# Bias rows on all partitions, bias columns by load, group 0's gate biases on VectorE, and a last store from ScalarE's queue

## The diff under test

Seven things change in the head and at the end. The bias rows of the first layer and `W_b` are loaded into all 128 partitions of one tile `rows`, in place of three partitions or one. The bias columns `W_b`, `Q_b` and `K_b` are loaded as columns of 128 values of 4 bytes, in place of products that turn rows into columns. `gate_row` and the products with `ones` go; ScalarE halves the gate row in place. Group 0's gate biases are added by VectorE in PSUM, in two halves (`bias_first_gates`), in place of a product by `spread` in each half. Three warming products run after the gate weights are turned, in place of two. `A` with its column and `C` with its column lie side by side, so that one product and one copy take what two took. The last half of the output is stored from ScalarE's queue; the query and key weights too are loaded from that queue. Besides, the order of the calls in all five programs is another one (not shown, but for the head of TensorE's and VectorE's).

```diff
-            engine.dma_start(rows[0:96:32, k * D:(k + 1) * D], t[name].to_broadcast([3, D])).then_inc(rows_in, 16)
+        def load_rows(engine):
+            for k, name in enumerate(("L0_gnn_b_loop", "L0_gnn_bg_loop", "L1_gnn_W_b")):
+                row = t[name] if k < 2 else t[name].unsqueeze(0)
+                engine.dma_start(rows[:, k * D:(k + 1) * D], row.to_broadcast([128, D])).then_inc(rows_in, 16)
...
-                engine.dma_start(bias_row[:, k * D:(k + 1) * D], t[name].unsqueeze(0)).then_inc(scores_in, 16)
+        def load_columns(engine):
+            engine.dma_start(W_wb[:, D:D + 1], t["L1_gnn_W_b"].unsqueeze(1)).then_inc(column_in, 16)
+            engine.dma_start(W_wb[:, D + 1:D + 2], t["L1_gnn_Q_b"].unsqueeze(1)).then_inc(score_columns_in, 16)
+            engine.dma_start(W_wb[:, D + 2:D + 3], t["L1_gnn_K_b"].unsqueeze(1)).then_inc(score_columns_in, 16)
...
         def sync_program(sp, S):
             load_first_half(sp, S, 1)
-            load_gate_row(sp, 1)
             load_gate_weights(sp)
+            load_value_weights(sp)
             load_x(sp, S, 1)
-            load_score_weights(sp)
+            load_columns(sp)
             load_adj(sp, S, 0)
...
-            store_last(sp, S, 1)
...
+        def fold_rows(act):
+            act.wait_ge(rows_in, 48)
+            nc.scalar.activation(rows[:, 0:D], rows[:, 0:D], ACT.Copy, scale=0.5).then_inc(rows_moved, 1)
...
+        def bias_first_gates(dve, S, half):
+            first = half == 0
+            two = slice(graphs_of(half)[0], graphs_of(half)[-1] + 1)
+            dve.wait_ge(S["hg_first" if first else "hg"], 1)
+            dve.wait_ge(rows_moved, 1)
+            nc.vector.tensor_tensor(hg_view[:, two, :], hg_view[:, two, :], each_graph(gate_rows, 2), ALU.add)\
+                .then_inc(S["biased_first" if first else "biased"], 1)
...
-            nc.vector.tensor_copy(W_wb[:, D:D + 3], b_pv[:, 3 * D:3 * D + 3])
-            nc.vector.tensor_copy(QwT[:, :], b_pv[:, D:2 * D])
-            nc.vector.tensor_copy(KwT[:, :], b_pv[:, 2 * D:3 * D]).then_inc(score_weights_moved, 1)
+            nc.vector.tensor_copy(QKT[:, :], b_pv[:, D:3 * D]).then_inc(score_weights_moved, 1)
...
         def vector_program(dve, S):
             first_statistics(dve, S, 0, half=0)
             first_statistics(dve, S, 0, half=1)
-            fold_gate_rows(dve)
             first_norm(dve, S, 0, half=0)
             first_statistics(dve, S, 1)
             first_norm(dve, S, 0, half=1)
+            fold_turned(dve)
+            fold_gate_row(dve)
+            first_statistics(dve, S, 2)
+            bias_first_gates(dve, S, 0)
+            bias_first_gates(dve, S, 1)
+            gated_values(dve, S, 0, half=0)
             fold_gate_rest(dve)
-            fold_turned(dve)
-            first_statistics(dve, S, 2)
-            gated_values(dve, S, 0, half=0)
             gated_values(dve, S, 0, half=1)
...
-                nc.tensor.matmul(hg_view[:, b, :], graph(h0T[g % 2], b), w_hg[:, :], start=b % 2 == 0, stop=False)
-            pe.wait_ge(folded, 5)
-            b = graphs_of(half)[0]
-            nc.tensor.matmul(hg_view[:, b:b + 2, :], spread[:, :], twice(parts[:, :]), start=False, stop=True)\
-                .then_inc(S["hg_first" if first else "hg"], 1)
+                ins = nc.tensor.matmul(hg_view[:, b, :], graph(h0T[0], b), w_hg[:, :], start=True, stop=True)
+            ins.then_inc(S["hg_first" if first else "hg"], 1)
...
-            for k in range(3):
-                ins = nc.tensor.matmul(b_pv[:, 3 * D + k:3 * D + k + 1], bias_row[:, k * D:(k + 1) * D], ones[:, 0:1],
-                                       start=True, stop=True)
...
-            nc.tensor.matmul(b_pv[:, 4 * D:5 * D], ones[:, :], rows[0:1, 0:D], start=True, stop=True)
...
-            nc.tensor.matmul(b_pv[:, 2 * D:3 * D], ones[:, :], bias_row[:, 0:D], start=True, stop=True)\
...
         def tensor_program(pe, S):
             turn_gate_weights(pe)
+            keep_busy(1)
+            turn_score_weights(pe)
+            gate_product(pe)
+            turn_first(pe, S, 0, half=0)
             keep_busy(2)
-            turn_first(pe, S, 0, half=0)
-            gate_product(pe)
-            turn_score_weights(pe)
             turn_first(pe, S, 0, half=1)
...
+                load_rows(act)
+                load_query_key_weights(act)
...
                 scalar_program(act, main)
+                store_last(act, main, 1)
```

More of the change, by code:

```diff
@@ L34 @@
 HW_COLS = D + 2
-CONSTANTS = 9
+CONSTANTS = 8
 NAMES = (
@@ L142, in build @@
         W_wb = sb("W_wb", [128, D + 3])
[L143 to L149, removed]
+        WgT = sb("WgT", [128, 128])
+        QKT = sb("QKT", [128, 2 * D])
+        AC = sb("AC", [128, 2, D + 1])
+        A, C = AC[:, 0, 0:D], AC[:, 1, 0:D]
+        a_col, c_col = AC[:, 0, D:D + 1], AC[:, 1, D:D + 1]
         w_hg = sb("w_hg", [128, 2 * D])
@@ L153, in build @@
         v_bias = sb("v_bias", [128, 1])
[L154 to L157, removed]
+        rows = sb("rows", [128, 2 * D + HW_COLS])
+        gate_rows = rows[:, 0:2 * D]
+        hw_row = rows[:, 2 * D:2 * D + HW_COLS]
+        rest = sb("rest", [128, D])
+        parts = sb("parts", [128, D], BF16)
         over = sb("over", [128, GROUPS])
@@ L205, in graph, with each_graph @@
             return tile[:, b * D:(b + 1) * D]
-        def twice(row):
-            return row.unsqueeze(1).to_broadcast([128, 2, row.shape[1]])
+        def each_graph(row, count=PER):
+            return row.unsqueeze(1).to_broadcast([128, count, row.shape[1]])
         def by_graph(tile):
@@ L221, in build @@
         products_in = sem("products_in")
-        scores_in = sem("scores_in")
+        column_in = sem("column_in")
+        score_columns_in = sem("score_columns_in")
+        rows_moved = sem("rows_moved")
         turned = sem("turned")
@@ L551, in gate_tanh @@
             two = slice(graphs_of(half)[0], graphs_of(half)[-1] + 1)
-            act.wait_ge(S["hg_first" if first else "hg"], g + 1)
+            if g == 0:
+                act.wait_ge(S["biased_first" if first else "biased"], 1)
+            else:
+                act.wait_ge(S["hg"], g + 1)
             wait(act, S["vals"], g - 1)
@@ L590, in scalar_program @@
             one_hot(act, S, 0)
+            one_hot(act, S, 1)
             gate_tanh(act, S, 0, half=0)
+            relu_first(act, S, 1)
             gate_tanh(act, S, 0, half=1)
-            relu_first(act, S, 1)
             fold_queries_keys(act)
-            one_hot(act, S, 1)
+            mask(act, S, 0)
+            mask(act, S, 1)
+            relu_first(act, S, 2)
+            gate_tanh(act, S, 1)
+            fold_scores(act)
+            gate_tanh(act, S, 2)
             one_hot(act, S, 2)
-            gate_tanh(act, S, 1)
@@ L609, in scalar_program @@
             relu_first(act, S, 4)
-            relu_second(act, S, 1)
+            exponentials(act, S, 0)
+            v_to_sbuf(act, S, 1)
+            pT_to_sbuf(act, S, 0)
             gate_tanh(act, S, 4)
[L612 to L615, removed]
             relu_second(act, S, 2)
             relu_first(act, S, 5)
+            mask(act, S, 2)
+            attention(act, S, 0)
             mask(act, S, 3)
+            v_to_sbuf(act, S, 2)
@@ L642, in scalar_program @@
             attention(act, S, 2)
             pT_to_sbuf(act, S, 3)
+            mask(act, S, 5)
             relu_first(act, S, 8)
+            one_hot(act, S, 7)
+            relu_second(act, S, 5)
+            mask(act, S, 6)
+            gate_tanh(act, S, 7)
+            v_to_sbuf(act, S, 5)
+            exponentials(act, S, 4)
+            attention(act, S, 3)
+            pT_to_sbuf(act, S, 4)
             one_hot(act, S, 8)
             one_hot(act, S, 9)
-            v_to_sbuf(act, S, 5)
@@ L648, in scalar_program @@
-            exponentials(act, S, 4)
             relu_second(act, S, 6)
+            relu_first(act, S, 9)
+            mask(act, S, 7)
             gate_tanh(act, S, 8)
-            attention(act, S, 3)
-            pT_to_sbuf(act, S, 4)
-            relu_first(act, S, 9)
-            mask(act, S, 6)
+            v_to_sbuf(act, S, 6)
             exponentials(act, S, 5)
-            v_to_sbuf(act, S, 6)
+            one_hot(act, S, 10)
+            attention(act, S, 4)
+            pT_to_sbuf(act, S, 5)
@@ L657, in scalar_program @@
+            gate_tanh(act, S, 9)
             relu_second(act, S, 7)
-            attention(act, S, 4)
-            gate_tanh(act, S, 9)
-            mask(act, S, 7)
-            pT_to_sbuf(act, S, 5)
             relu_first(act, S, 10)
+            exponentials(act, S, 6)
+            one_hot(act, S, 11)
+            pT_to_sbuf(act, S, 6)
+            v_to_sbuf(act, S, 7)
             mask(act, S, 8)
+            gate_tanh(act, S, 10)
             attention(act, S, 5)
-            v_to_sbuf(act, S, 7)
@@ L689, in scalar_program @@
             gate_tanh(act, S, 12)
+            relu_second(act, S, 10)
```

(155 more changed lines are left out.)

392 lines of the change are left out of this document (181 added, 211 removed), and 1 row of the table NAMES.

## The computation

```python
def direction(x, W, Wg, b, bg, onehot):          # "loop": adj_t == 1
    h = x @ W.T
    g = h @ Wg.T
    vals = (h + b) * sigmoid(g + bg)
    return onehot @ vals
...
h = maximum(layernorm(x), 0)
x = x + relu(... + direction(h, W_loop, Wg_loop, b_loop, bg_loop, adj_t == 1))
h = maximum(layernorm(x), 0)
f = h @ W_w.T + W_b
q = f @ Q_w.T + Q_b
k = f @ K_w.T + K_b
e = q @ k.T / sqrt(128)
e = where(e >= 0, e, 0.2 * e)
e = where(adj == 0, -1e9, e)
x = x + relu(softmax(e) @ f)
```

## Baseline

| | |
|---|---|
| time, median of 3 runs | 145.92 us (145.86 to 146.8) |
| profiled execution, its time | 147.22 us |
| span of the profiled execution | 145.4 us |
| TensorE products, busy | 134.4 us (92%), 1045 instructions |
| VectorE, busy | 122.2 us (84%), 527 instructions |
| GpSimd, busy | 113.0 us (78%), 212 instructions |
| ScalarE, busy | 104.8 us (72%), 286 instructions |
| chain that ended last | TensorE 79%, GpSimd 5%, VectorE 5%, no visible wait 3%, DMA 2% |
| granted TensorE clock, mean | 0.995 of full speed |

### Profiler output for the unedited kernel

The page is one execution under the profiler, slowest core; times in us unless marked ns, Lnnn a source line. Parts: engine busy times, 40 slices in busy tenths (PEclk is TensorE's granted clock), DMA queues, the critical chain, the costliest instruction groups (busy, mean ns, idle before and its releaser), DMA issues.

```text
span 145.4 us, 3735 instructions
## 1 busy us (share of the span) xinstructions
PE 134.4 (92%) x1045; PEld 120.6 (83%) x1045; DVE 122.2 (84%) x527; ACT 104.8 (72%) x286; POOL 113.0 (78%) x212
## 2 busy tenths in 40 slices
PE   7699969999999999999999999999999998999830
PEld 2379958989898989989898989898989896989620
DVE  0999988979998989899989999998789697898760
ACT  0556764475695987699789689885698958799910
POOL 8688799995969796999999896989698936763330
PEclk9999999999999999999999999999999999999997
DMA  3798270204220527040555500422002050023143
GB/s 88 214 297 216 77 198 21 72 2 144 77 74 0 144 78 215 0 128 24 144 146 149 147 0 0 137 82 77 0 5 71 3 147 5 0 72 108 51 119 94
DMA packets 26136, 13.17 MB, mean 91 GB/s; under 512 B 889, under 2 KB 26114, under 8 KB 26114
## 3 DMA queue, kind: packets, MB, share of 16 engines
q1 hardware_dynamic: 25830, 12.78, 30.7%
q10 hardware_dynamic: 284, 0.13, 0.3%
HBM read 8.72 MB, written 4.19 MB: 89 GB/s over the span
## 4 chain that ended last, share of the span: by engine, by line
PE 79%; POOL 5%; DVE 5%; issue 3%; DMA 2%; ACT 1%; POOLq 0%; DVEq 0%
PE b_agg L1191 9%; PE b_e L1222 9%; PE b_hg L1209 9%; PE b_turn L1113 9%; PE b_v L1200 9%; PE b_pv L1231 8%; PE b_hg L1168 8%; PE b_hg L1181 8%; PE b_v L1113 5%; DMA pool_of_tiles<-in_x 2%; PE b_hg L1178 2%; POOL pool_of_tiles L400 2%; POOL pool_of_tiles L416 1%; DVE bn L745 1%; PE b_hg L1154 1%
## 5 line engine op out<-in xcount | busy, mean ns | idle before, releaser
L745 DVE BATCH_NORM_STATS2 bn<-pool_of_tiles 128x6 f32<-128x128 f32 x128 | 27.6, 277 | 3.0 <-DMA pool_of_tiles<-in_x 2.6
L409 POOL TENSOR_SCALAR pool_of_tiles<-pool_of_tiles,neg_means,roots 128x128 f32<-128x128 f32 x60 | 28.1, 480 | 1.3
L400 POOL TENSOR_SCALAR pool_of_tiles<-pool_of_tiles,neg_means,roots 128x128 f32<-128x128 f32 x60 | 27.0, 463 | 0.5
L416 POOL TENSOR_TENSOR pool_of_tiles<-att,pool_of_tiles 128x512 f32<-128x512 f32 x15 | 19.0, 1273 | 6.6 <-ACT att L509 6.6
L379 POOL TENSOR_TENSOR roots<-variances,minus_half 128x8 f32<-128x8 f32 x13 | 21.3, 1641 | 0.0
L545 ACT ACTIVATE p<-logits,neg_max 128x128 f32<-128x128 f32 x64 | 20.5, 399 | 0.6 <-DVE neg_max L843 0.6
L1191 PEld LDWEIGHTS b_agg<-vals,onehot 128*128 128x128 f32 x128 | 15.9, 191 | 4.0 <-issue 3.8
L1231 PE MATMUL b_pv<-hW,pT 128*128 128x129 f32 x128 | 17.1, 276 | 1.0 <-ACT att L509 0.7
L509 ACT ACTIVATE att<-b_pv,rinv 128x128 f32<-128x128 f32 x60 | 17.1, 373 | 1.0 <-DVE rinv L865 1.0
L1191 PE MATMUL b_agg<-vals,onehot 128*128 128x128 f32 x128 | 17.1, 277 | 0.6 <-issue 0.6
L1209 PE MATMUL b_hg<-w_hw,pool_of_tiles 128*128 128x130 f32 x128 | 17.2, 276 | 0.0
(11 more groups left out here) (148 smaller groups left out, 273.8 us busy)
## 6 DMA issues: line engine op xcount, KB each, us to landing
adj<-in_adj SPq DMA_DIRECT2D x16, 256.0 KB, 2.9
pool_of_tiles<-in_x SPq DMA_DIRECT2D x15, 256.0 KB, 2.8
out<-pool_of_tiles SPq DMA_DIRECT2D x15, 256.0 KB, 2.3
out<-pool_of_tiles SPq DMA_DIRECT2D x2, 128.0 KB, 2.8
pool_of_tiles<-in_x ACTq DMA_DIRECT2D x1, 128.0 KB, 2.9
pool_of_tiles<-in_x SPq DMA_DIRECT2D x1, 128.0 KB, 2.6
W_loop<-in_L_gnn_W_loop SPq DMA_DIRECT2D x1, 64.0 KB, 2.1
Wg_loop<-in_L_gnn_Wg_loop SPq DMA_DIRECT2D x1, 64.0 KB, 2.0
```

Source lines behind the costliest of these rows:

```text
L400: ins = pool.tensor_scalar(graph(xn0[r], b), graph(x[g % X_RING], b), neg_means[m][:, 0, b:b + 1], rstd[0][m][:, b:b + 1], ALU.add, ALU.mult)
L409: ins = pool.tensor_scalar(graph(xn1[r], b), graph(x1[g % Y_RING], b), neg_means[r][:, 1, b:b + 1], rstd[1][r][:, b:b + 1], ALU.add, ALU.mult)
L745: ins = nc.vector.bn_stats(bn[k][r][:, b, :], graph(tile, b))
```

## Measured

The kernel now needs 4.6% more time.

The changed kernel takes 153.29 us (median of 4 runs, 152.13 to 153.66), the kernel before in the same comparison 146.36 us. The ratio is 1.046, with a 95% interval of 1.039 to 1.053: about 6.9 us by the medians, or 4.6% by the ratio, slower. The profiled execution has a span of 151.9 us, against 145.4 us.

The account below looks back on a forecast made before the run. TensorE was taken to bound the long middle (busy all 30.00 us from 30 to 60 us), the head being less clear. Sum: 145.9 - 1.8 (TensorE) + 0.5 (VectorE) - 0.4 (last store) = 144.2 us, range 142.4 to 146.0.

Parts of the forecast that it names:

- the head to hand over as early as before: Head to long middle: condition under which every TensorE instruction removed in the middle shortens the whole; no size given.
- its strongest way to a slower kernel: Head bound by VectorE and whole-bias-tile loads: TensorE savings only widen its 20 us gap; 147.0 us; over 1% slower, 0.08.
- TensorE's 1.8 us saved: TensorE: bias-turning, gate-bias and row-spreading products go, one warming product is added; 1.8 us net gain.
- VectorE's bias additions, charged with 0.5 us: Head, group 0: two additions, 0.66 us each, 1.3 us more work, partly offset; delay of values charged 0.5 us.
- The last store, counted with 0.4 us: End: second store on ScalarE's queue need not follow the first's issue; at most 0.7 us gained, 0.4 us counted.

## Afterwards

### Why the prediction was wrong

The forecast was 144.2 us, faster, with a range of 142.4 to 146.0 us; the kernel took 153.29 us. The step that failed is that the sum had no term for the new loads, and so took the head to hand over as early as before.

**The loads, counted as nothing in the sum.** The main cause of the slower time is the way in which the three bias rows are loaded: each load reads one row of 512 bytes 128 times, once for each partition. With the three loads taken from other addresses, with as many bytes and packets, the kernel took 149.2 us, so three of the 4.6 points were gone. With the same three loads added to the old kernel, into a tile that nothing reads, the old kernel went from 147.0 to 152.4 us; there part of the price is that its gate bias row stood behind them on the same queue, and VectorE waited 2.4 us for it. The chain is in the traces: from 4 to 6 us the DMA engines moved 139 GB/s, and 250 with other addresses; the key weight landed 6.0 us after its issue in place of 4.3; TensorE waited 3.02 us for it and VectorE 2.38 us for the second x tile. Behind the wait TensorE's granted clock fell to 0.50. From the transposes that had waited to the end of group 0's gate products it took 5.94 us, and 3.56 us for the same products with other addresses, at 1.00. Group 0's relational product (`onehot` with the gated values) began at 18.78 us, with other addresses at 15.02 us, before the change at 12.19 us.

The other 2.3 us, or 1.6 points, stay open. They remained with the rows from other addresses (149.2 us) and with the rows left out (148.98 us).

The prediction did name the loads of whole bias tiles, in its strongest way to a slower kernel, but gave them no price: the 147.0 us there go by VectorE's 1.3 us alone, and add up only roughly (145.9 + 1.3 = 147.2 us, or 146.8 us with the store's 0.4 us). It also read a DMA share of 1.00 from 8 to 10 us as nearly full; the next window of the same trace has 1.15. The number of bytes was not it: with the rows left out altogether the time was 148.98 us, within 0.2 us of the same bytes from other addresses.

Loads on one queue also held up loads on the other. With other addresses the second x tile, on SyncE's queue, was ready 1.4 us earlier, though the rows are on ScalarE's; and in the old kernel with the added rows on ScalarE's queue, a weight on SyncE's queue landed after 5.0 us in place of 2.0. The Trainium skill, in DMA: Bandwidth & Descriptors, section Queues, rings and completion order, states that each DMA engine takes turns between the queues that have work for it. These delays fit that; the taking of turns itself no run here shows.

**TensorE's 1.8 us saved.** The products did go, but no gain from that shows. The prediction made their worth depend on the head handing over as early as before. It did not: from 4 to 10 us TensorE worked 0.91 + 0.29 + 0.69 = 1.89 of 6.00 us. Even with the rows from other addresses its busy time in the whole run was 134.1 us, against 134.4 us before: 0.3 us less, and not 1.8. No run puts these products back alone, so what they are worth stays open. The middle stayed bound by TensorE (29.49 of 30.00 us from 30 to 60 us).

**VectorE's bias additions, charged with 0.5 us.** Their size was right: 0.70 us each, and 0.66 us was the estimate. The delay was larger than charged. With the rows from other addresses, where the kernel still was about 2.4 us slower than before, the relational product of group 0 began 2.8 us later than before: 0.3 us because the gate sums were ready later (11.17 against 10.85 us), 1.5 us because from there to the last gated values it took 2.7 in place of 1.2 us, and 1.0 us because the h product of group 1 came in between. That is a reading of two traces, not a proof: with three pairs of calls exchanged as well, to undo part of it, the runs spread from 148.0 to 150.8 us and no gain could be told. Nor need all of the rest lie in the head: group 3's relational product began at 31.55 us with other addresses and at 30.51 us without the rows, before at 30.56 us, and yet these spans ended 2.1 and 1.7 us later. The order of the calls behind the head is another one too; no run puts it back.

**The last store, counted with 0.4 us.** No gain shows. The second store was issued without waiting for the first, but from the last addition to the end it took 3.95 us, and 4.0 us before; the store on ScalarE's queue landed 3.4 us after its issue, where the median of both was 2.8 us. The old end itself scatters by more than the term: in the old kernel with the three added loads, whose end is unchanged, it took 2.8 us, and the two issues 0.91 us in place of the 1.45 us that the prediction went by.

**What the prediction did not name.** The new order puts the transposes of the key weight ahead of the gate product. With the transposes of the value, query and key weights put back behind the first half's, and all loads kept, the kernel took 151.63 us: about 2 us less by the ratios, whose intervals just overlap. So the order made the late load dearer, and was not the main cause. Nor did the prediction name the clock. The slow products are part of the loss in the head, 2.4 us by the two traces above; how much of that reaches the whole time, no run separates. Without the column loads the gate products took 2.15 us in place of 3.11 us, and the kernel still took 154.04 us, as the gated values were ready only 0.26 us earlier.

### What to carry to other kernels

A load is priced by where its bytes lie as well as by how many they are: three loads at the start of a kernel, each of one row of memory read by all 128 partitions, cost some 4 us here (153.29 against 149.2 us), where the same bytes from distinct addresses and no such loads at all differed by 0.2 us. The kernel before spread a row by a TensorE product of 0.41 us. Before counting on a saving in the head, look at the landing times of the loads on which an in-order engine waits, and at the products behind the wait: they may run at the lower clock.

### What the runs showed of the hardware

- With three loads that each read one 512-byte row 128 times, the DMA engines moved 139 GB/s from 4 to 6 us at a share of 0.88, where 0.92 gave 250 GB/s with distinct addresses. The low rate stands in every run with these loads: 105 GB/s without the column loads, 116 with the transposes put back, 133 in the old kernel with the loads added. The high share does not come back: 0.46, 0.70 and 0.55 in these three. What happens inside the memory, no run here shows.
- Loads of 128 values of 4 bytes, three of them, cost nothing that could be measured beside the slow rows: 153.29 us with them and 154.04 us without.
- After a stretch in which TensorE worked 0.29 of 2.00 us, its granted clock was 0.50. The eight gate products took 3.11 us, with the clock back up before their end, and 1.89 us at 1.00 with the rows from other addresses.
- The record of the clock and the length of products do not always agree. With other addresses and three pairs of calls exchanged, the transpose of the key weight took 0.42 us, as in the changed kernel at a granted 0.50, and 0.27 us with other addresses alone; yet the record says 1.00 in both. Without the column loads it took 0.42 us under a record of 1.00 as well. The Trainium skill, in TensorE: Matmul & The Clock Gate, section Part 1: The HAM clock gate, warns that such clock records have been seen to be unreliable; the runs here agree, with these numbers.
